# A variance chain moved to GpSimd, and final additions shared between engines

### What does this kernel compute?

```python
x = x + attention(_layernorm(x), ctx, ctx, pos, mask, Wq, Wk, Wv, Wo)   # 32 heads, 8 K/V heads, rotary
x = x + ffn(_layernorm(x), ...)                                          # 16 experts, 2 per token, and a shared one

def _layernorm(x, axis=-1, eps=1e-05):
    m = jnp.mean(x, axis=axis, keepdims=True)
    v = jnp.var(x, axis=axis, keepdims=True)
    return (x - m) / jnp.sqrt(v + eps)

def step(y, p):                       # over the experts
    w1, b1, w2, b2, w3, b3, ge = p
    h = jax.nn.silu(xt @ w1 + b1) * (xt @ w2 + b2)
    return (y + ge[:, None] * (h @ w3 + b3), None)
```

### What was edited?

The second half's `invert_std` of the prologue goes from VectorE to GpSimd, behind two weight splits there and ahead of Q0's rotation. At the end, the second rank's loads are issued from ScalarE's queue; for tiles 1 and 4 ScalarE scales both loaded rows by their gates and GpSimd adds them to the tile, while VectorE adds the other six.

```diff
+POOL_ADDS = (1, 4)
...
             for b in range(B):
-                for k in range(TOP):
-                    first = (k * B + b) * P
-                    sp.dma_start(gather_y[:, k * B + b, :], y_dram[first:first + P, :]).then_inc(y_gathered[b], 16)
+                sp.dma_start(gather_y[:, b, :], y_dram[b * P:(b + 1) * P, :]).then_inc(y_gathered[b], 16)
             for b in range(B):
 
-                sp.wait_ge(routed_added, b + 1)
+                if b in POOL_ADDS:
+                    sp.wait_ge(pool_added, POOL_ADDS.index(b) + 1)
+                else:
+                    sp.wait_ge(routed_added, b + 1 - sum(p < b for p in POOL_ADDS))
                 sp.dma_start(out[:, b, :], acc[:, b, :]).then_inc(stored, 16)
...
+            for n in range(YBUF):
+                act.wait_ge(y_stored[n], 16 * len(range(n, NB, YBUF)))
+            act.wait_ge(rt_out, NB)
+            for b in range(B):
+                first = (B + b) * P
+                nc.scalar.dma_start(gather_y[:, B + b, :], y_dram[first:first + P, :]).then_inc(y_gathered[b], 16)
+            act.wait_ge(gate_found, 1)
+            for b in POOL_ADDS:
+                act.wait_ge(y_gathered[b], 32)
+                for k in range(TOP):
+                    n = k * B + b
+                    nc.scalar.activation(gather_y[:, n, :], gather_y[:, n, :], ACT.Copy,
+                                         scale=rank_gate[:, n:n + 1]).then_inc(scaled, 1)
...
             for i in range(3, 5):
                 split_qkv(i, 0)
+            pool.wait_ge(stats_ready, 2 * B)
+            invert_std(nc.gpsimd, link, 1)
             rotate(PROLOGUE_Q[0], -1)
...
+            for i, b in enumerate(POOL_ADDS):
+                if i == 0:
+                    pool.wait_ge(y_added, B)
+                for k in range(TOP):
+                    pool.wait_ge(scaled, TOP * i + k + 1)
+                    if k > 0:
+                        pool.wait_ge(pool_first, i + 1)
+                    nc.gpsimd.tensor_tensor(acc[:, b, :], acc[:, b, :], gather_y[:, k * B + b, :],
+                                            ALU.add).then_inc((pool_first, pool_added)[k], 1)
...
             project_out(PROLOGUE_Q[0], -1)
-            dve.wait_ge(stats_ready, 2 * B)
-            invert_std(nc.vector, link, 1)
             for n in PROLOGUE_Q[1:]:
                 project_out(n, -1)
             normalise(1, 2)
...
-            link(nc.vector.reduce_sum(rank_gate[:, :], sums_e[:, :, :], AX_X))
+            nc.vector.reduce_sum(rank_gate[:, :], sums_e[:, :, :], AX_X).then_inc(gate_found, 1)
+            dve.wait_ge(gate_found, 1)
...
             for b in range(B):
-                add_routed(b)
+                if b not in POOL_ADDS:
+                    add_routed(b)
```

More of the change, by code:

```diff
@@ L409, in build @@
         routed_added = sem("routed_added")
+        scaled = sem("scaled")
+        gate_found = sem("gate_found")
+        pool_first = sem("pool_first")
+        pool_added = sem("pool_added")
         stored = sem("stored")
```

### Where does the old version spend its time?

One profiled execution on the slowest core, in us unless ns is written; L12 is line 12 of the kernel. 1 busy time (PEld: TensorE's weight loads), 2 busy tenths in 40 slices (PEclk: granted clock), 3 DMA queues, 4 the chain that ended last, 5 costly groups with the idle time before them and its releaser, 6 DMA issues.

```text
span 814.8 us, 11226 instructions
## 1 busy us (share of the span) xinstructions
PE 747.8 (92%) x3771; PEld 620.0 (76%) x3771; DVE 596.4 (73%) x1019; ACT 296.9 (36%) x865; POOL 303.2 (37%) x279
## 2 busy tenths in 40 slices
PE   2889999999999999999999999999998969999970
PEld 2767887888788878878887887888776758777750
DVE  6979887886888698778869887886888586333335
ACT  2633434342543334344424434442444341222210
POOL 3554234322523343253316235322422423565530
PEclk9989999999999999999999999999999998999995
DMA  9211021002102010210011011001047405445528
GB/s 351 83 47 53 1 78 34 19 1 78 51 0 77 0 51 0 77 51 0 24 53 51 0 77 46 5 0 42 1 172 305 170 5 193 142 159 163 166 96 309
DMA packets 22723, 65.90 MB, mean 81 GB/s; under 512 B 5491, under 2 KB 5619, under 8 KB 20262
## 3 DMA queue, kind: packets, MB, share of 16 engines
q1 hardware_dynamic: 17734, 49.27, 16.6%
q0 software_dynamic: 4960, 16.26, 6.3%
HBM read 53.19 MB, written 12.32 MB: 80 GB/s over the span
## 4 chain that ended last, share of the span: by engine, by line
PE 70%; DVE 21%; ACT 3%; issue 3%; DMA 2%; POOL 1%; DVEq 0%; SPq 0%; POOLq 0%; ACTq 0%
PE bank_ps L562 16%; PE bank_ps L564 16%; PE bank_ps L563 16%; PE bank_ps L820 7%; PE bank_ps L666 4%; PE bank_ps L839 3%; PE bank_ps L674 3%; ACT sb_probs L957 2%; DVE sb_probs L1317 2%; DVE sb_rope_b L1288 2%; DVE sb_rope_b L1287 2%; DVE sb_rope_a L1286 2%; DVE sb_capped L1296 2%; PE bank_ps L805 2%; DVE sb_neg_max L1301 1%
## 5 line engine op out<-in xcount | busy, mean ns | idle before, releaser
L957 ACT ACTIVATE sb_probs<-sb_capped,sb_neg_max 128x128 f32<-128x128 f32 x256 | 99.8, 391 | 92.8 <-DVE sb_neg_max L1301 92.7
L1104 POOL TENSOR_TENSOR sb_q_t<-sb_rope_a,sb_rope_b 128x512 f32<-128x512 f32 x64 | 82.4, 1287 | 121.5 <-DVE sb_rope_b L1288 121.5
L562 PE MATMUL bank_ps<-sb_act_hi,sb_wq_lo 128*128 128x512 f32 x256 | 104.6, 409 | 4.2 <-DVE sb_rope_b L1288 4.2
L562 PE MATMUL bank_ps<-sb_wo_hi,sb_o_lo 128*128 128x512 f32 x256 | 101.6, 397 | 2.3 <-DVE sb_o_lo L1329 2.2
L564 PE MATMUL bank_ps<-sb_act_hi,sb_wq_hi 128*128 128x512 f32 x256 | 100.8, 394 | 0.0
L563 PE MATMUL bank_ps<-sb_act_lo,sb_wq_hi 128*128 128x512 f32 x256 | 100.4, 392 | 0.0
L564 PE MATMUL bank_ps<-sb_wo_hi,sb_o_hi 128*128 128x512 f32 x256 | 99.9, 390 | 0.0
L563 PE MATMUL bank_ps<-sb_wo_lo,sb_o_hi 128*128 128x512 f32 x256 | 99.8, 390 | 0.0
L965 ACT CAST sb_o_hi<-bank_ps 128x512 fp32r<-128x512 f32 x64 | 37.5, 586 | 116.7 <-PE bank_ps L564 116.7
L1071 POOL TENSOR_TENSOR sb_wq_lo<-sb_wq_raw,sb_wq_hi 128x512 fp32r<-128x512 f32 x32 | 41.3, 1291 | 101.9 <-ACT sb_wq_hi L888 101.9
L950 ACT CAST sb_probs_hi<-bank_ps 128x512 fp32r<-128x512 f32 x64 | 37.6, 587 | 98.1 <-PE bank_ps L674 98.1
(11 more groups left out here) (233 smaller groups left out, 1583.3 us busy)
## 6 DMA issues: line engine op xcount, KB each, us to landing
sb_wq_raw<-wq SPq DMA_DIRECT2D x8, 1024.0 KB, 4.8
sb_wo_raw<-wo SPq DMA_DIRECT2D x8, 1024.0 KB, 4.7
sb_res<-w SPq DMA_DIRECT2D x16, 512.0 KB, 6.6
sb_wkv_raw<-wkv SPq DMA_DIRECT2D x8, 512.0 KB, 5.6
sb_res<-w SPq DMA_DIRECT2D x16, 256.0 KB, 7.2
sb_gather_y<-y_scratch SPq DMA_DIRECT2D x16, 256.0 KB, 5.5
sb_acc<-x SPq DMA_DIRECT2D x2, 1024.0 KB, 8.9
rows_scratch<-sb_q_t SPq DMA_DIRECT2D x8, 256.0 KB, 4.2
```

Source lines behind the costliest of these rows:

```text
L562: pe.matmul(out_ap, st_lo, mv_hi, start=first, stop=False)
L957: ins = nc.scalar.activation(probs[:, s % 2, j, :], capped[:, s % 2, j, :], ACT.Exp, bias=neg_max[:, s % 2, j:j + 1], scale=1.0, accum_out ...
L1104: nc.gpsimd.tensor_tensor(dst, rope_a[:, part, :], rope_b[:, part, :], ALU.add).then_inc(roped, 1)
```

### How long did it take before?

| what | value |
|---|---|
| time, median of 3 runs | 816.53 us (816.48 to 817.39) |
| the profiled execution's own time | 816.7 us |
| its span in the profile | 814.8 us |
| PE busy | 747.8 us (92%) |
| DVE busy | 596.4 us (73%) |
| ACT busy | 296.9 us (36%) |
| POOL busy | 303.2 us (37%) |
| POOL, one 128x512 float32 tensor_tensor (L1104) | 1287 ns |
| y rows, 16 loads of 256 KB | 5.5 us from issue to landing |

### Faster or slower?

The edit hardly moved the run time (-0.38%).

The changed kernel took 813.82 us as the median of 10 runs (812.69 to 815.42), against 816.72 us for the kernel before on the same chip: a ratio of 0.9962, 95% interval 0.9953 to 0.9971. That is about 3 us less. The profiled execution took 814.11 us; its span is 812.3 us against 814.8.

The account below looks back on a forecast made before the run. The prediction took VectorE's chain to hold TensorE in the prologue, TensorE to bound the loop and transfers the end. Prologue 3.0 and end 0.5 us off 816.53 gave 813.0 us, 8 times in 10 between 811.5 and 814.8.

Parts of the forecast that it names:

- TensorE held up by VectorE: Prologue: Q3's matmuls idle 4.20 us until VectorE's chain ends and Q1 is read; without it Q3 starts at about 38.
- the chain's price: Prologue: VectorE makes the second variance chain from 34.80 to 40.25 us and only then rotates Q1.
- GpSimd's queue: Prologue: chain of 5 us there delays Q1's rotation to about 43.3; 3.0 us reaches attention, bounds 1.5 to 4.5.
- The loop: Attention loop behind the prologue: bound by TensorE, it keeps the 3.0 us won in front.
- the step that was mis-sized: End: two load queues lift only the reloads' slower start, 249 to 390 GB/s; at most about 1 us, taken as 0.5.
- The additions taken from VectorE: End: four fewer of VectorE's last fourteen additions (10.24 us) would save 2.9 us there, but transfers hardly leave room.
- the way to a slower kernel that the prediction named: End: tile-order stores wait for GpSimd's tile 4 adds, 2 us beyond VectorE; with no prologue gain, 818.5 us; slower: 0.05.

### Why was the prediction right, and where it missed?

The main cause of the gain is the move of the second half's variance chain, in the prologue, from VectorE to GpSimd. With that move alone the kernel took 813.2 us against 816.8 us (ratio 0.9957, interval 0.9943 to 0.9971); with the second load queue and GpSimd's additions at the end alone it took 816.80 against 816.79 us. The prediction's sum was 3.0 us from the prologue and 0.5 us from the end; the whole change measured 2.9 us. Q0 to Q3 and V below are projections, one after the other on TensorE; each fills a bank, from which VectorE multiplies a Q with the cosines and sines before GpSimd adds the two parts.

**TensorE held up by VectorE.** The prediction said that Q3's projection waited for VectorE, which made the variance chain before it read Q1's bank, and that without the chain Q3 could follow Q2 at once. It does: TensorE's idle time of 4.20 us in front of Q3 is gone. Q3 began at 42.40 us before and begins at 39.08 us now, though the changed trace had VectorE's first product of Q0 1.0 us later. The granted clock shows a second part of it. Three stretches, two of the trace before and one of the changed kernel's (us from and to, length, busy time of PE, PEld, DVE, ACT and POOL, granted clock, DMA share, GB/s):

```profile
42.40:44.00 1.60, 1.60 (x4) 1.31 (x5) 1.57 (x3) 0.00 (x0) 1.57 (x2) 0.50 0.45 182
44.00:45.50 1.50, 1.50 (x5) 1.17 (x4) 0.47 (x1) 0.00 (x0) 1.50 (x2) 0.50 0.00 0
...
38.20:41.90 3.70, 3.70 (x17) 2.79 (x15) 2.14 (x4) 0.96 (x2) 3.67 (x4) 1.00 0.01 2
```

In the 4.2 us before 42.40 TensorE ran no matmul, and then it was granted 0.50 of full speed, the 1.2 GHz level, to 45.5 and a little beyond; in the changed trace the clock stayed at 1.00, 2.4 GHz, while Q3 ran. Q3 took about 4.6 us before (42.40 to 46.95) and takes 2.9 us now (39.08 to 41.97). A later slow stretch in front of attention is in both traces (0.50 from 51 to 54 us in the changed one; 0.80 on average from 49.5 to 54.6 and 0.71 from 54.6 to 57 before).

**The order was half of it, the engine the other half.** With the chain kept on VectorE and only put behind Q1's products, the kernel took 815.1 us: 1.7 us of the 3.6 us. TensorE then waited 4.13 us one projection later, in front of V, and V ran at 0.50 of the clock from 46 to 48 us. So the bank held in front of Q3 was not the whole cause; the chain's time on VectorE (5.4 us in the kernel before) stood on the path to the normalisation of the second half, and the move to GpSimd took it off. Whether the chain on VectorE, at a time when GpSimd is idle, would have done nearly as well was not tried.

**Why the chain was so long on VectorE.** Twelve operations on 128 x 4 values took 5.4 us, and three of them 3.6 us (1.16, 1.21 and 1.20); the others took about 0.16 us. The rows of the kernel before, VectorE's and GpSimd's:

```profile
35.01 1.16 DVE L449 TENSOR_SCALAR sb_rstd<-sb_var_eps 128x4 int32<-128x4 int32 x1
36.20 1.21 DVE L450 TENSOR_SCALAR sb_minus_half<-sb_var_eps 128x4 f32<-128x4 f32 x1
37.45 1.20 DVE L452 TENSOR_TENSOR sb_tmp<-sb_rstd 128x4 f32<-128x4 f32 x1
38.68 0.16 DVE L453 TENSOR_TENSOR sb_tmp<-sb_tmp,sb_minus_half 128x4 f32<-128x4 f32 x1
...
34.85 1.29 POOL L1104 TENSOR_TENSOR sb_q_t<-sb_rope_a,sb_rope_b 128x512 f32<-128x512 f32 x1 [1.77 <-DVE sb_rope_b L1288]
36.09 1.30 POOL L1071 TENSOR_TENSOR sb_wkv_lo<-sb_wkv_raw,sb_wkv_hi 128x512 fp32r<-128x512 f32 x1
37.35 1.28 POOL L1071 TENSOR_TENSOR sb_ctx_lo<-sb_probs,sb_ctx_hi 128x512 fp32r<-128x512 f32 x1
```

The three long ones stood beside GpSimd's 128 x 512 additions and subtractions, and ended 0.03 us after them at most. The Trainium skill, "SBUF — State Buffer", section "Who interferes with whom", says that VectorE shares a pair of ports with GpSimd and uses it for instructions with two inputs in SBUF or in a two-port mode, and that whoever issues second is then blocked for the other's whole instruction; these traces agree, with 1.2 us where 0.16 us was the price alone. The chain's first operation, which began at 34.80 us, before GpSimd's at 34.85, took 0.17 us. L452 has two inputs in SBUF; in which mode L449 and L450 ran is not in the trace. No run kept GpSimd idle beside the chain, so the reading rests on these times. The prediction read the 5.4 us as the chain's price, which was right for the sum, and did not see that more than half of it (3.57 us less three times 0.16, so 3.1 us) was waiting for GpSimd, which fell idle at 38.63 us, where the short operations begin.

**GpSimd's queue takes part of it back.** This was foreseen as the limit, with the chain from 33.1 to 38.1 us there; it ran from 34.16 to 38.43, so that a late start and a shorter chain nearly cancelled, which is luck, and Q1's rotation ended at 43.41 us where 43.3 was foreseen. VectorE does wait for the rotations, 1.53 and 1.23 us, and normalisation, which now runs beside a full GpSimd, takes 4.77 us where it took 3.92 in the kernel before:

```profile
49.12 3.92 DVE L1259 TENSOR_SCALAR sb_q_t<-sb_acc,sb_mean_var,sb_rstd 128x512 f32<-128x512 f32 x4
```

Three of its four operations now take 1.48 or 1.49 us and the other 0.55; before, two took 1.60 and 1.48 and two 0.54, the latter beside an idle GpSimd. The prediction took 3.0 us as what reaches attention, between 1.5 and 4.5. The first capped scores, where attention begins, came 2.66 us earlier on the trace, and 3.66 us earlier counted from VectorE's first product of Q0; the chain's move alone measured 3.6 us (2.4 to 4.7 by its interval), the whole change 2.9. The term was of the right size.

**The loop keeps it.** From the first capped scores to the first reload of y both traces have 738 us (738.26 and 738.59), as predicted for a stretch that TensorE sets.

**The end: the step that was mis-sized.** The prediction gave it 0.5 us, from two queues that lift the slow start of the reloads. The start was higher, 350 to 400 GB/s in the first full slices where the trace before had 249 to 384 (the prediction read 390). But a dip to 255 to 274 GB/s came later, and the two queues with GpSimd's additions alone measured 0.0 us (ratio 1.0000, interval 0.9991 to 1.0009). The slow start was not the one queue's doing, or not all of it: with only the chain moved, the one queue reached 328 to 391 GB/s in those slices. So the term took for a lasting cost what in large part differs from one execution to the next. With 6.3 MB to move at about 400 GB/s, an estimate of 15.7 us of the last 19 to 20 us are transfers, whoever issues them and whoever adds. The Trainium skill, "DMA: Bandwidth & Descriptors", section "Issuing engines are not separate DMA queues", says that transfers started by several engines run on the same 16 DMA engines and only the time of issuing is saved; this case agrees: issuing fell from 8.2 to 4.0 us, and the time stayed.

**The additions taken from VectorE.** The prediction counted 2.9 us for four of them and held them worth nothing in time, since the transfers set the end. They were worth nothing, and for a second reason too. Beside GpSimd's additions some of VectorE's took 1.41 to 1.63 us instead of 0.74, so twelve cost it 11.2 us where sixteen had cost 11.5. And when VectorE made all sixteen again, with the two queues kept, it finished 1.2 us earlier after the first reload, and the kernel still took 813.8 us. The two limits lie close together: where VectorE added alone, the transfers ran on at 369 GB/s or more but for one dip, and the end followed them; where GpSimd added too, VectorE's slowed additions came last, and the rate in the last slices fell to 211 GB/s in the changed kernel and to 76 with the old prologue. SyncE did wait for GpSimd's additions before it could store in tile order, 5.9 us in two waits of the changed trace, the way to a slower kernel that the prediction named; without these waits, VectorE adding all, the time was the same.

**What stays open.** In the three profiled executions with the chain on GpSimd, TensorE's first 128 x 512 matmuls kept the slow pitch (0.43 us from one to the next, 0.23 at full clock) until 23.7 to 24.4 us, in the three without only until 21.9 to 22.0, and VectorE's first product of Q0 came 1.0 to 1.3 us later. This precedes every instruction that was moved. Whether it belongs to these kernels or came in three executions by chance stays open; the measured gain is net of whatever it costs. What makes the dips in the transfer rate is not known either: they come with one queue and with two, with GpSimd's additions and without.

### What carries over to other kernels?

Follow a chain of tiny operations back to who else is using the memory at that moment: 0.16 us operations that take 1.2 us beside GpSimd's 128 x 512 operations, and end when those end, are waiting, and moving them to GpSimd itself removes the waiting along with the work. Before you spread additions over engines at the end of a kernel, divide the bytes still to be moved by the rate the transfers already reach; if that nearly fills the stretch, as 15.7 of 19 to 20 us here, faster issuing and more adders have little to gain. And when a bank is held, try both remedies in thought, a new order and another engine: here the order alone gave half.

### What did the runs show of the hardware?

Small VectorE operations ended within 0.04 us of the end of the GpSimd operation they stood beside, in three kernels (the one before, the one with the end's changes alone, the one with the chain behind Q1's products), at 0.97 to 1.22 us instead of 0.16. The exchange at the end was nearly even: four 128 x 512 additions moved from VectorE to GpSimd lengthened VectorE's other twelve by 2.4 us in sum (951 ns against 750 ns each). And after 4.2 us without a matmul, TensorE ran the next 3 us at 0.50 of its clock, which cost the 12 matmuls of one projection about 1.7 us (4.6 against 2.9 us). With the chain behind Q1's products the clock fell after a pause of 4.13 us as well, but later: 0.93 on average from 45.1 to 46.0 us, where the matmuls had resumed at 45.13, and 0.50 from 46 to 48.
